# Idle fp16 matmuls of 384 columns on TensorE in the decoder and the tail

## The edit

TensorE's program gets a helper `busy(n, bank)`, which issues n fp16 products of an identity with 384 columns of the weights; nothing reads what they write. In the decoder `busy` stands in two places of a step, between the seed with its `mlp` piece and `recur`, and behind `recur`: three and two products in a step without an `mlp` piece, one and two with one, fewer in steps 0 to 2 of chunks 1 to 11. In the tail, groups of 1 to 14 stand behind five `mlp` pieces. As the idle products write into `p_small`, the centred values move from `p_small` to `p_x1`.

```diff
--- before.py
+++ after.py
@@ -884,7 +884,7 @@
                     mm(p_t[0:D, 0:CC], A("Wo"), hist[:, :]).then_inc(S["f_mm"], 1)
                 elif u == 2:
                     pe.wait_ge(S["h2"], k + 1)
-                    mm(p_small[:, 0:CC], Bc("center"), h2[:, :]).then_inc(S["fcen"], 1)
+                    mm(p_x1[:, 0:CC], Bc("center"), h2[:, :]).then_inc(S["fcen"], 1)
                 elif u == 3:
                     pe.wait_ge(S["fsq"], k + 1)
                     mm(p_a[:, 0:1], sq[:, :], Bc("mean")[:, 0:1]).then_inc(S["fvar"], 1)
@@ -908,14 +908,24 @@
                     pe.wait_ge(S["at"], k + 1)
                     pe.transpose(p_x1[:, CC:2 * CC], parts[:, :], A("ident")).then_inc(S["ab_mm"], 1)
 
+            MLP_SLOTS = (1, 2, 3, 6, 7, 8, 9, 11, 12, 13)
+
+            def busy(n, bank):
+
+                for _ in range(n):
+                    mm(bank[:, 128:512], ident16[:, :], Ua[:, 1024:1408])
+
             def dec_body(k, behind, extra={}):
                 for u in range(CH_T):
                     seed(lambda part: zcs[part][:, :], k * CH_T + (T + u))
                     if behind:
                         mlp(u, k - 1)
+                    if u not in extra:
+                        busy((0 if u < 3 else 1) if behind and u in MLP_SLOTS else 3, p_small)
                     if u in extra:
                         extra[u]()
                     recur(0, 2, k * CH_T + (T + u), 0)
+                    busy(0 if behind and u in (0, 1) else 2, p_small)
 
 
             rivals = wrow[0:1, :].rearrange("p (h t b) -> p h t b", h=2, b=B)
@@ -934,6 +944,7 @@
             pe.wait_ge(L["hb"][0], 2 * T + 1)
             for u in range(CH_T):
                 mlp(u, CHUNKS - 1)
+                busy({2: 2, 3: 14, 6: 1, 9: 8, 12: 2}.get(u, 0), zA)
                 if u == 10:
                     rival_weights(1)
             pe.wait_ge(S["ab"], CHUNKS)
@@ -1174,8 +1185,8 @@
 
                 if u == 1:
                     act.wait_ge(S["fcen"], k + 1)
-                    act.activation(sq[:, :], p_small[0:D, 0:CC], ACT.Square).then_inc(S["fsq"], 1)
-                    act.copy(cen[:, :], p_small[0:D, 0:CC]).then_inc(S["cenc"], 1)
+                    act.activation(sq[:, :], p_x1[0:D, 0:CC], ACT.Square).then_inc(S["fsq"], 1)
+                    act.copy(cen[:, :], p_x1[0:D, 0:CC]).then_inc(S["cenc"], 1)
                 elif u == 7:
                     act.wait_ge(S["u_mm"], 2 * k + 2)
                     act.activation(usq[:, :], p_b[:, 0:256], ACT.Square).then_inc(S["usq"], 1)
```

## What the kernel has to compute

```python
def step(carry, xw):
    h, c = carry
    z = xw + h @ U
    i, f, g, o = jnp.split(z, 4, axis=-1)
    ...
    c = f * c + i * g
    h = o * jnp.tanh(c)
    return ((h, c), h)
...
latent = jnp.concatenate([h_fwd, h_bwd], axis=-1)
rep = jnp.broadcast_to(latent[:, None, :], (x.shape[0], x.shape[1], 2 * H))
dec = _lstm(rep @ Wd + bd, Ud, return_sequences=True)
return dec @ Wo + bo
...
h = h + attn(layernorm(h))
h = h + ffn(layernorm(h))     # top-k of the tokens by a linear weight, gelu MLP on those
```

## Baseline

| | before |
|---|---|
| median of 3 executions | 727.43 us |
| the profiled execution | 727.68 us |
| its span in the profile | 725.9 us |
| TensorE busy (matmul) | 552.2 us, 76% |
| VectorE busy | 509.2 us, 70% |
| ScalarE busy | 316.7 us, 44% |
| GpSimd busy | 83.0 us, 11% |
| mean granted TensorE clock | 0.543 of full |

### One profiled run, no edit

One profiled execution on the slowest core, in us unless ns is written; L12 is line 12 of the kernel. 1 busy time (PEld: TensorE's weight loads), 2 busy tenths in 40 slices (PEclk: granted clock), 3 DMA queues, 4 the chain that ended last, 5 costly groups with the idle time before them and its releaser, 6 DMA issues.

```text
span 725.9 us, 29086 instructions
## 1 busy us (share of the span) xinstructions
PE 552.2 (76%) x10352; PEld 456.8 (63%) x10352; DVE 509.2 (70%) x3804; ACT 316.7 (44%) x2000; POOL 83.0 (11%) x288
## 2 busy tenths in 40 slices
PE   6998999888888888888875576776777667677753
PEld 5766878667777777777764455565555555556542
DVE  5787888898777777777776565665666666566565
ACT  2676555555555555555553233333333333333320
POOL 7673011000000000000000011011011001101101
PEclk9997555555555555555555555555555555555555
DMA  8990000000000000000000000000000000000001
GB/s 326 385 389 11 3 4 2 4 3 3 4 1 0 0 0 0 0 0 0 0 3 2 1 3 0 0 0 0 0 0 0 0 0 0 0 0 0 1 1 23
DMA packets 5764, 21.19 MB, mean 29 GB/s; under 512 B 2625, under 2 KB 2755, under 8 KB 3654
## 3 DMA queue, kind: packets, MB, share of 16 engines
q1 hardware_dynamic: 4134, 19.64, 7.2%
q0 software_dynamic: 768, 0.53, 0.3%
q10 hardware_dynamic: 800, 0.20, 0.1%
HBM read 19.98 MB, written 0.39 MB: 28 GB/s over the span
## 4 chain that ended last, share of the span: by engine, by line
issue 78%; PE 7%; DVE 6%; POOL 4%; DMA 3%; ACT 2%; POOLq 1%; SPq 0%; DVEq 0%
DMA X<-xg 3%; POOL rt L495 2%; PE p_a L507 1%; PE p_x L507 1%; PE p_b L507 1%; PE zA L507 1%; POOL ru L495 1%; DVE prod L1487 1%; ACT p_x L1159 1%; POOL rstd L495 1%; DVE qsum L1212 1%; DVE G L1493 1%; POOLq L494 1%; DVE ha L1506 1%; PE p_t L507 0%
## 5 line engine op out<-in xcount | busy, mean ns | idle before, releaser
L1159 ACT ACTIVATE p_x<-G 128x8 f32<-128x8 f32 x576 | 103.8, 180 | 217.4 <-DVE G L1493 217.4
L507 PE MATMUL zA<-ha,Ua 128*128 128x8 f16 x1149 | 113.7, 175 | 70.8 <-DVE ha L1506 68.4
L1487 DVE SCALAR_TENSOR_TENSOR prod<-G 128x16 f32<-128x16 f32 x576 | 101.2, 176 | 80.8 <-ACT G L1153 77.1
L1506 DVE TENSOR_TENSOR ha<-osc,p_x 128x8 f16<-128x8 f32 x576 | 93.8, 163 | 85.2 <-ACT p_x L1159 81.7
L507 PEld LDWEIGHTS zA<-ha,Ua 128*128 128x128 f16 x1149 | 82.0, 105 | 113.4 <-DVE ha L1506 104.6
L1153 ACT ACTIVATE G<-zA 128x24 f32<-128x24 f32 x384 | 72.6, 189 | 127.4 <-PE zA L507 125.3
L507 PE MATMUL zA<-ha,Ul 128*128 128x8 f16 x1149 | 105.6, 168 | 0.0
L1493 DVE SCALAR_TENSOR_TENSOR G<-prod 128x8 f32<-128x8 f32 x576 | 96.1, 167 | 6.6
L1499 DVE TENSOR_SCALAR osc<-G 128x8 f32<-128x8 f32 x576 | 95.0, 165 | 0.0
L507 PE MATMUL zA<-hb,Ua 128*128 128x8 f16 x1149 | 92.4, 174 | 0.5 <-DVE hb L1512 0.2
L507 PEld LDWEIGHTS zA<-ha,Ul 128*128 128x128 f16 x1149 | 86.0, 109 | 0.1
(11 more groups left out here) (288 smaller groups left out, 1579.5 us busy)
## 6 DMA issues: line engine op xcount, KB each, us to landing
X<-xg SPq DMA_DIRECT2D x8, 1024.0 KB, 15.2
XT<-xt SPq DMA_DIRECT2D x8, 1024.0 KB, 17.0
ca<-packa SPq DMA_DIRECT2D x2, 512.0 KB, 16.6
ca<-packa SPq DMA_DIRECT2D x1, 768.0 KB
ca<-packa SPq DMA_DIRECT2D x1, 264.5 KB, 3.4
emb<-table,hidx POOLq DMA_INDIRECT x16
ca<-packa SPq DMA_DIRECT2D x1, 210.5 KB
out<-fin SPq DMA_DIRECT2D x2, 96.0 KB, 1.9
```

The costliest lines, as they stand in the source:

```text
L507: return pe.matmul(o, l, r, start=start, stop=stop, skip_group_check=True)
L1159: act.activation(tc[d], G[d][:, 1 - par, 0, :], ACT.Tanh, scale=0.5).then_inc(L["tanhc"][d], 1)
L1487: v.scalar_tensor_tensor(prod[d][:, :, :], G[d][:, par, 2:4, :], 1.0, G[d][:, par, 0:2, :], ALU.add, ALU.mult).then_inc(L["prod"][d], 1)
L1506: v.tensor_tensor(ha[d][:, :], osc[d][:, :], tc[d], ALU.mult).then_inc(L["ha"][d], 1)
```

## On the chip

Change in run time: +1.5%.

The changed kernel took 738.35 us in the median (736.08 to 740.78, 4 runs) against 727.5 us: 1.0149 times the time before, with a 95% interval of 1.0123 to 1.0175. It is slower by about 11 us.

A forecast was written before the change was run, and what follows sets the result against it. It took the decoder's recurrence, 192 steps of 1.62 us at half clock, as the bound, not TensorE's throughput. Terms: 727.4 + 1.5 - 9.6 - 1.2 = 718.1; it predicted 718.5 us, 709 to 730 in 8 cases of 10.

The forecast's parts named there:

- cold steps: Decoder, until the clock rises: idle products overrun their gaps at half clock, some 0.4 us a step, 1.5 us in all.
- the gain at full clock: Decoder steps: the low state's products get shorter at 2.4 GHz, 0.05 us a step over 192 steps, 9.6 us won.
- the tail: After the decoder: seven fp32 products run faster, 1.2 us won, if fourteen idle products fit the 3.85 us root wait.
- the strongest way to a slower kernel: Steps 0 to 2 of 11 chunks: clock drops, three cold steps of 0.4 us each, about 735 us; slower: 0.20.
- cost nothing in the gaps at full clock: Decoder step: two and three idle products (0.29, 0.43 us) fit before seed and state, 0.4 and 0.54 us apart.

## Looking back

### Why the prediction was wrong

The change puts fewer idle products into steps 0 to 2 of chunks 1 to 11, five in all and none behind `recur` in steps 0 and 1; these are the thin steps. The main cause of the measured slowdown is that TensorE's granted clock fell to half (1.2 GHz) behind the thin steps in each of these chunks, and that the idle products of the next steps, which fit their gaps at full clock, then overran them. At half clock the new state waited 0.67 us for its first product instead of 0.22 us, and a step took 2.0 us instead of 1.6. With the same idle products put into the thin steps as into the others, the kernel took 727.96 us, 1.0011 times the time before (0.9996 to 1.0026), against 738.35 us as changed. So the 10.4 us between these two belong to the thin steps, which are all that differs. In the profiled executions the decoder alone became 9.0 us longer, while the span grew by 8.4 us.

The prediction, 718.5 us, was the time before plus three terms (cold steps, the gain at full clock, the tail), and it named one rival to them. Each is judged by itself.

- The cold steps, "until the clock rises: three or four steps, 1.5 us in all". This is the step that failed. It counted one rise of the clock, at the decoder's start, and no fall behind it. The trace shows a fall in each of chunks 1 to 11, and behind it one to four intervals of up to 2.03 us where 1.605 is the step at full clock, about 12 us in all. The price of one such step, forecast at 0.4 us, was right. At the start itself the 1.5 us came out at about 1.4 by another make-up: the first gates came 1.0 us later, because three idle products stood at half clock where TensorE had no wait to fill, and one step took 2.01 us. With no idle products in steps 0 to 4 of these chunks the price only moved to step 5 and behind and grew, to 746.72 us; that rules out that the long steps came from the work which steps 2 to 4 also do.
- The same fall had been named as the strongest way to a slower kernel, at three cold steps in each of 11 chunks and 735 us. In size that was close: 33 cold steps and 13.2 us were forecast, 32 lengthened intervals and 12.0 us were measured. But it was given too little weight, a chance of 0.20 for a slower kernel. What could have raised it: the fall at the end of the pixel stage, where the clock went from 1.00 to 0.50 in the profile before, comes behind a 1.74 us gap of TensorE; and the diff leaves two steps in a row with no idle product behind `recur`. TensorE was busy 1.16 and 1.21 us of 1.60 in two windows of these steps.
- The gain at full clock, forecast at 0.05 us a step. It is mis-sized by a factor of three: a step went from 1.62 to 1.605 us, 0.015 us. Over 191 steps that is 2.9 us instead of 9.6. It was taken from the ratio of 0.7 between an fp32 product of one column at full and at half clock, which does not hold for the fp16 products of 8 columns on this loop. The loop's stretch from the first low product to the gates went only from 0.28 us (501.97 to 502.25 in the profile before) to 0.27 us (578.69 to 578.96 after), so nearly all of it is time that does not follow the clock. On this the Trainium skill, in "TensorE: Matmul & The Clock Gate", section "Single matmul latency", puts the fixed part of a single bf16 product's latency at about 183 ns at half clock and 166 ns at full. Taken over to the fp16 products here, with one such latency on the loop, an estimate from that page would be 17 ns a step; the 15 ns of this trace are close to it.
- The tail, forecast to win 1.2 us if its fourteen idle products in a row fit in TensorE's wait for the root. It gave 1.17 us (23.93 to 22.76 us from the last gates to the end), and the products fit; the fp32 pair behind them took 0.49 us instead of 0.79. But the gain hangs on the clock: where the clock fell earlier in the tail, in the kernel with the thin steps filled, the fourteen idle products took 4.66 us instead of 3.96, held up the product behind them, and the gain was gone (23.97 us). About half of the gain came with the clock that the decoder leaves behind: without any idle products in the tail one execution took 23.36 us there.

That the idle products cost nothing in the gaps at full clock was right: from VectorE's start on the new state to the state's first product it takes 0.22 us with them, without them and in the kernel before. They fit with little to spare, since each took 0.17 us (0.65 us for three and 0.48 us for two, to their modelled ends) and not the forecast 0.14. At half clock the same holds for products of 128 columns, with which the kernel took 728.61 us, 1.0009 times the time before; but the clock then stayed at half and nothing was gained.

What stays open: whether the decoder could keep the clock with no fall at all. With the thin steps filled it fell in two of the eleven chunks of the profiled execution, in one of them while the profile showed TensorE busy without a gap; why it fell there is not known, and a kernel that holds it throughout was not run. By an estimate from the measured terms it would have little to win: about 2.9 us from the steps at full clock, less 1.9 us at the start (1.0 us in front of the first gates and 0.9 us in the first three steps), and up to 1.2 us in the tail.

### What to carry to other kernels

Before filling gaps with idle products to raise the clock, measure what the chain of waits gains from a full clock: where it holds a few products of 8 columns in a step, that was 0.015 us of 1.62, and not the half that the clock's ratio suggests. Idle products that fit their gaps only at the full clock make every fall cost more than many steps win: one 2.0 us step ate the gain of some 27 steps (0.4 / 0.015). A schedule with idle products has to be read at its thinnest place, step by step with the granted clock beside it, and not by the average clock of the span, which rose here from 0.543 to 0.717 while the kernel became slower.

### What the runs showed of the hardware

The rise of the clock took different times in the same code. In the kernel without idle products in steps 0 to 4 of chunks 1 to 11, some chunks had one step of 2.0 us behind the one of 1.82 us in which the products begin, and others had five or more, with TensorE busy 2.00 of 2.00 us in each of the windows shown of one such chunk.

The time of such a kernel also scatters more: the four runs of the changed kernel spread over 4.7 us, the four of the kernel before beside them over 0.7 us, and nineteen later ones of the kernel before over 2.6 us. In the changed kernel the slowest run has the lowest mean clock (740.78 us, 0.712) and the fastest the highest (736.08 us, 0.717); with the thin steps filled it is the same (730.53 us, 0.744; 726.83 us, 0.760). That fits a number of falls that differs from run to run, but only one execution of each kernel was profiled, so it is not shown.
